# Interleaving the tile map's small VectorE operations, moving one shared-expert product, and summing batch 6 in PSUM

**Profile.** One profiled execution on the slowest core, in us unless ns is written; L12 is line 12 of the kernel. 1 busy time (PEld: TensorE's weight loads), 2 busy tenths in 40 slices (PEclk: granted clock), 3 DMA queues, 4 the chain that ended last, 5 costly groups with the idle time before them and its releaser, 6 DMA issues.

```text
span 370.1 us, 8284 instructions
## 1 busy us (share of the span) xinstructions
PE 361.3 (98%) x2582; PEld 329.5 (89%) x2582; DVE 270.9 (73%) x816; ACT 233.3 (63%) x487; POOL 224.3 (61%) x270
## 2 busy tenths in 40 slices
PE   7999999999999999999999899999999999999995
PEld 6889898898988889898888899999999998888884
DVE  4877597878879787877697976786777545346994
ACT  3774948749395693936556358999998766422230
POOL 3312516677667666765778765777777767716251
PEclk9999999999999999999999999999999999999999
DMA  6998993541807236682669948866665595669994
GB/s 204 392 309 231 275 387 158 191 182 38 309 27 277 94 128 242 222 320 85 259 216 288 337 158 259 274 200 188 194 216 179 182 293 197 238 255 413 415 414 159
DMA packets 44566, 86.98 MB, mean 235 GB/s; under 512 B 6634, under 2 KB 31343, under 8 KB 42737
## 3 DMA queue, kind: packets, MB, share of 16 engines
q1 hardware_dynamic: 36560, 68.02, 53.7%
q0 software_dynamic: 6864, 16.93, 12.4%
q10 hardware_dynamic: 1104, 1.58, 1.3%
HBM read 48.19 MB, written 42.40 MB: 245 GB/s over the span
## 4 chain that ended last, share of the span: by engine, by line
PE 89%; DVE 4%; DMA 3%; ACT 2%; issue 1%; POOL 1%; ACTq 0%; POOLq 0%; DVEq 0%
PE bank L1588 71%; PE bank L1895 4%; PE bank L1777 3%; PE bank L1595 3%; DMA y_by_token<-cy,dest 2%; PE bank L1733 2%; DMA wk<-in_L_attn_Wk 1%; PE bank L1637 1%; PE bank L1635 1%; ACT cy L984 1%; PE bank L1645 1%; PE bank L1944 1%; POOL y_by_token L735 1%; PE bank L1712 1%; DVE cxT_lo L1024 0%
## 5 line engine op out<-in xcount | busy, mean ns | idle before, releaser
L735 POOL DMA_INDIRECT y_by_token<-cy,dest x79 | 79.1, 1001 | 30.1 <-issue 16.6
L665 POOL DMA_INDIRECT rows_by_expert<-xn,slot x56 | 55.4, 990 | 18.8 <-issue 18.8
L790 ACT ACTIVATE xn<-x,shift,rstd 128x256 f32 (+1 forms) x56 | 29.1, 591 | 36.9 <-POOL shift L646 36.9
L984 ACT ACTIVATE cy<-bank,gate 128x256 f32<-128x256 f32 x79 | 31.0, 475 | 6.3 <-PE bank L1588 2.4
L1588 PE MATMUL bank<-v_hi,pT_hi 128*128 128x256 f32 x112 | 32.3, 288 | 0.0
L1588 PE MATMUL bank<-v_lo,pT_hi 128*128 128x256 f32 x112 | 31.7, 283 | 0.0
L1588 PE MATMUL bank<-v_hi,pT_lo 128*128 128x256 f32 x112 | 31.6, 282 | 0.0
L912 ACT ACTIVATE dh<-bank 128x512 f32<-128x512 f32 x14 | 8.4, 597 | 30.8 <-PE bank L1588 30.8
L1050 DVE TENSOR_REDUCE neg_max<-bank 128x1 f32<-128x512 f32 x32 | 21.4, 688 | 7.9 <-PE bank L1588 7.8
L1024 DVE TENSOR_TENSOR cxT_lo<-bank,cxT_hi 128x512 fp32r<-128x512 f32 x40 | 25.7, 683 | 1.8 <-ACT cxT_hi L771 1.6
L1588 PE MATMUL bank<-xT_hi,q_hi 128*128 128x512 f32 x64 | 25.5, 399 | 0.0
(11 more groups left out here) (317 smaller groups left out, 1279.9 us busy)
## 6 DMA issues: line engine op xcount, KB each, us to landing
cx<-rows_by_expert SPq DMA_DIRECT2D x76, 130.0 KB
y<-y_by_token SPq DMA_DIRECT2D x16, 512.0 KB, 11.0
we_hi_dram<-we_hi_part SPq DMA_DIRECT2D x7, 768.0 KB, 4.4
x_dram<-x SPq DMA_DIRECT2D x8, 512.0 KB, 3.3
x<-in_L_attn_x SPq DMA_DIRECT2D x7, 512.0 KB, 7.4
x2T_dram<-x2T_a SPq DMA_DIRECT2D x3, 1024.0 KB
we_hi<-we_hi_dram SPq DMA_DIRECT2D x1, 3072.0 KB, 11.0
rows_by_expert<-pads SPq DMA_DIRECT2D x1, 2080.0 KB
```

Of the source, the lines that this page charges most:

```text
L665: g.indirect_dma_start(rows_by_expert, bass.IndirectOffsetOnAxis(ap=slot[par][:, c:c + 1], axis=0), xn2_of(i, par)[:, c % NT, :], None).th ...
L735: g.indirect_dma_start(y_by_token, bass.IndirectOffsetOnAxis(ap=dest[m][:, s:s + 1], axis=0), cy[m % 2][:, s, :], None, bounds_check=2 * T ...
L790: last = a.activation(dst[:, j, 0:D], src, ACT.Identity, bias=shift[k][:, j:j + 1], scale=rstd[k][:, j:j + 1])
L984: a.activation(cy[m % 2][:, s, :], bank[6 + s // 2][:, s % 2 * D:(s % 2 + 1) * D], ACT.Copy, scale=gate[m][:, s:s + 1]).then_inc(S["cyr"], 1)
```

**Timings so far.**

| what | value |
|---|---|
| time, median of 3 runs | 373.68 us (371.66 to 374.21) |
| the profiled execution: its own time, its span | 371.93 us, 370.1 us |
| busy in the span: TensorE, VectorE, ScalarE, GpSimd | 361.3, 270.9, 233.3, 224.3 us |
| granted TensorE clock | 1.00 (0.95 in the last 17 us) |
| TensorE busy in 200 to 210, 210 to 220, 220 to 300, 300 to 315 us | 9.15, 9.72, 79.96, 14.47 us |
| gate product of batch 2 (12 matmuls), start to the next instruction's start | 313.32 to 314.72 us |
| last addition of VectorE ends; span ends | 366.03 us; 370.1 us |

**Computes.**

```python
x = x + attn(layernorm(x))                # 8 batches of 512 rows, width 256, softmax attention
xf = layernorm(x).reshape(4096, 256)
shared = silu(xf @ Sg) * (xf @ Su) @ Sd   # shared expert, hidden width 256
probs = softmax(xf @ Wr)                  # 16 experts
topk_p, topk_i = top_k(probs, 2)
for each expert e:                        # hidden width 128, c = weight of expert e for the row
    acc += (silu(xf @ Wg[e]) * (xf @ Wu[e]) @ Wd[e]) * c[:, None]
out = x + acc + shared                    # all float32
```

**Modification.**

- The functions `map_counts`, `map_slots` and `map_tiles` are gone. Their operations stand singly or in twos between the large operations of the first quad (halves of `c_x`, `add_early`, `c_mul`, and the parts of `c_gate`). Where each small operation waited for the one ahead of it (`chained`), one large operation now stands in between before the wait (`settled`). No operation is added or dropped.
- In the last quad's step, the gate product of batch 2 on TensorE stands ahead of `c_dn(q - 1)` instead of behind it.
- For batch 6, the sum of the two expert outputs (made by GpSimd) was added to the residual in SBUF in the middle of `hidden(7)`, and the shared expert's output later (`shared_rows(6)`). Now, after `hidden(7)`, it is added to the shared output in its two PSUM banks, and these to the residual. Its store is in two halves. GpSimd's addition for batch 7 no longer waits for batch 6's.

```diff
-            c_x(0)
-            map_counts()
-            c_gate(0, 0)
-            add_early(0)
-            map_slots()
+            front_map()
             quads(dve, c_step)
...
+            def front_map():
+                after(v_.tensor_tensor(count[:, :], next_row[:, :], region_start[:, :], ALU.subtract))
+                c_x(0, halves=[0])
+                settled()
+                after(v_.tensor_scalar(count_i[:, :], count[:, :], -1.0, 0.0, ALU.add, ALU.max))
+                c_x(0, halves=[1])
+                settled()
+                after(v_.tensor_scalar(pairs_i[:, :], count_i[:, :], P.bit_length(), None, ALU.logical_shift_right))
+                after(v_.tensor_scalar(tiles_i[:, :], count_i[:, :], P.bit_length() - 1, None, ALU.logical_shift_right))
+                add_early(0, halves=[0])
+                settled()
+                after(v_.tensor_copy(pairs_of[:, :], pairs_i[:, :]))
+                after(v_.tensor_copy(tiles_of[:, :], tiles_i[:, :]))
+                add_early(0, halves=[1])
+                settled()
+                after(v_.tensor_tensor_scan(pair_scan[:, :], ones_e[:, :], pairs_of[:, :], 0.0, ALU.mult, ALU.add))
+                gate_pick(0, 0)
...
+            def c_step_first(q, m):
+                settled()
+                after(v_.tensor_tensor_scan(single_end[:, :], ones_e[:, :], singles_of[:, :], 0.0, ALU.mult, ALU.add))
+                after(v_.scalar_tensor_tensor(units[:, :], singles_of[:, :], in_single[:, 0:1], units[:, :], ALU.mult,
+                                              ALU.add))
+                c_mul(q, halves=[0])
+                settled()
+                after(v_.scalar_tensor_tensor(ends[:, :], single_end[:, :], in_single[:, 0:1], ends[:, :], ALU.mult,
+                                              ALU.add))
+                c_mul(q, halves=[1])
+                settled()
+                after(v_.tensor_scalar(passed[:, :], ends[:, :], slot_no[:, 0:1], None, ALU.is_le))
+                c_x(q + 1, halves=[0])
...
+            def add_summed_in_banks(b, summed, turn):
+                dve.wait_ge(S["y_summed"], summed)
+                for m in range(2):
+                    dve.wait_ge(S["ddn"], 2 * b + m + 1)
+                    v_.tensor_tensor(down_banks(b)[m][:, :],
+                                     y[0][:, b, 2 * m:2 * m + 2, :].rearrange("p j d -> p (j d)"),
+                                     down_banks(b)[m][:, :], ALU.add).then_inc(S["y_banked"], 1)
+                dve.wait_ge(S[f"res_in{b}"], 16)
+                for m in range(2):
+                    dve.wait_ge(S["y_banked"], 4 * turn + 1 + m)
+                    rows = res[b][:, 2 * m:2 * m + 2, :].rearrange("p j d -> p (j d)")
+                    v_.tensor_tensor(rows, down_banks(b)[m][:, :], rows, ALU.add).then_inc(S[["y_half", "dsum"][m]], 1)
...
-            hidden(7, lambda: add_summed(6, 4))
-            dve.wait_ge(S["y_added"], 4)
-            shared_rows(6)
+            hidden(7)
+            add_summed_in_banks(6, 4, 2)
...
+                if last:
+                    d_gu(EARLY, 0, parts=[0])
                 if not first:
                     c_dn(q - 1)
-                if last:
-                    d_gu(EARLY, 0, parts=[0])
```

More of the change, by code:

```diff
@@ L563, in store_final, with store_half @@
                     sp.wait_ge(S["y_first"], 1)
-                elif b in (1, 2, 3, 6):
-                    sp.wait_ge(S["y_added"], [1, 2, 3, 6].index(b) + 1)
-                if b >= 4:
+                elif b < 4:
+                    sp.wait_ge(S["y_added"], b)
+                else:
                     sp.wait_ge(S["dsum"], b + 1)
                 sp.dma_start(out_v[ORDER[b]], res[b].rearrange("p j d -> p (j d)")).then_inc(S["out_done"], 16)
+            def store_half(b, m):
+                if m == 0:
+                    sp.wait_ge(S["y_half"], 2)
+                else:
+                    sp.wait_ge(S["dsum"], b + 1)
+                sp.dma_start(out_v[ORDER[b]][:, 2 * m * D:(2 * m + 2) * D],
+                             res[b][:, 2 * m:2 * m + 2, :].rearrange("p j d -> p (j d)")).then_inc(S["out_done"], 16)
             sp.wait_ge(S["c_out0"], 32 * QUADS)
@@ L583, in _ @@
             load_y(B // 2 + 3)
-            for b in [0, 1, 2, 4, 3, 5, 6]:
+            for b in [0, 1, 2, 4, 3, 5]:
                 store_final(b)
+            for m in range(2):
+                store_half(6, m)
             for j in range(0, NT, 2):
                 store_last_rows(sp, j)
-            sp.wait_ge(S["out_done"], 16 * (B - 1 + NT))
+            sp.wait_ge(S["out_done"], 16 * (B + NT))
         @block.gpsimd
@@ L761, in _ @@
             sum_rows(7)
-            pool.wait_ge(S["y_added"], 4)
             add_sum(7, 5, "y_last")
@@ L1270, in d_h, with add_shared @@
                     lo(dh_of(b)[1][:, f, :], dh_at(b, f), dh_of(b)[0][:, f, :], "dhl")
-            def add_shared(b, to):
-                for m in range(2):
+            def add_shared(b, to, halves=(0, 1)):
+                for m in halves:
                     dve.wait_ge(S["ddn"], 2 * b + m + 1)
@@ L1277, in add_shared, with add_early @@
                     last = v_.tensor_tensor(rows, down_banks(b)[m][:, :], rows, ALU.add)
[L1278 to L1282, removed]
+                if 1 in halves:
+                    last.then_inc(S["dsum"], 1)
+            def add_early(b, halves=(0, 1)):
+                if 0 in halves:
+                    dve.wait_ge(S[f"res_in{b}"], 16)
+                add_shared(b, res[b], halves)
             batches(dve, step)
@@ L1345, in _ @@
             made = [3]
[L1347 to L1351, removed]
             def after(instruction):
@@ L1355, in after @@
                 made[0] += 1
[L1357 to L1400, removed]
@@ L1402, in map_read, with settled @@
+            def settled():
+                dve.wait_ge(S["map_step"], made[0])
             def map_read():
@@ L1406, in map_read, with c_x @@
                 v_.tensor_copy(tile_expert[:, :], bank[5][:, 2 * REST:3 * REST]).then_inc(S["map_ready"], 1)
-            def c_x(q):
-                for h in range(2):
+            def c_x(q, halves=(0, 1)):
+                for h in halves:
                     dve.wait_ge(S["cxh"], 2 * q + h + 1)
@@ L1412, in c_x, with c_mul @@
                        cxT_hi[:, 4 * h:4 * h + 4, :].rearrange("p k t -> p (k t)"), "cxl")
-            def c_mul(q, last=False):
-                for h in range(2):
+            def c_mul(q, last=False, halves=(0, 1)):
+                for h in halves:
                     if h and paired(q + 1):
@@ L1446, in c_h, with gate_pick @@
                    chT_hi[:, 0:tiles, :].rearrange("p s t -> p (s t)"), "chl")
-            def c_gate(q, m):
+            def gate_pick(q, m):
                 rows = gathered(q, m)[0]
@@ L1467, in c_gate, with gate_dest @@
                 v_.tensor_tensor(best_of, chosen, expert, ALU.is_equal).then_inc(S["cbest"], 1)
+            def gate_dest(q, m):
+                rows = gathered(q, m)[0]
                 dve.wait_ge(S["cbest"], q + 1)
@@ L1472, in c_gate, with gate_max @@
                     .then_inc(S["cdest"], 1)
+            def gate_max(q, m):
+                rows = gathered(q, m)[0]
                 dve.wait_ge(S["cdest"], 2 * q + 2)
@@ L1476, in c_gate @@
                     .then_inc(S["cgate"], 1)
+            def c_gate(q, m):
+                gate_pick(q, m)
+                gate_dest(q, m)
+                gate_max(q, m)
+            def front_map():
[15 more added lines that the diff above has]
+                gate_pick(0, 0)
+                dve.wait_ge(S["pool_step"], 21)
+                settled()
+                after(v_.tensor_scalar(pair_end[:, 1:E + 1], pair_scan[:, :], float(PAIRS), None, ALU.min))
+                gate_dest(0, 0)
+                settled()
+                after(v_.tensor_tensor(taken[:, :], pair_end[:, 1:E + 1], pair_end[:, 0:E], ALU.subtract))
+                after(v_.tensor_scalar(ends[:, :], pair_end[:, 1:E + 1], in_pair[:, 0:1], None, ALU.mult))
+                gate_max(0, 0)
+                settled()
+                after(v_.scalar_tensor_tensor(singles_of[:, :], taken[:, :], -2.0, tiles_of[:, :], ALU.mult, ALU.add))
+                after(v_.tensor_scalar(units[:, :], taken[:, :], in_pair[:, 0:1], None, ALU.mult))
@@ new lines, in c_step_first @@
+            def c_step_first(q, m):
+                settled()
+                after(v_.tensor_tensor_scan(single_end[:, :], ones_e[:, :], singles_of[:, :], 0.0, ALU.mult, ALU.add))
+                after(v_.scalar_tensor_tensor(units[:, :], singles_of[:, :], in_single[:, 0:1], units[:, :], ALU.mult,
+                                              ALU.add))
+                c_mul(q, halves=[0])
+                settled()
+                after(v_.scalar_tensor_tensor(ends[:, :], single_end[:, :], in_single[:, 0:1], ends[:, :], ALU.mult,
+                                              ALU.add))
+                c_mul(q, halves=[1])
```

(51 more changed lines are left out.)

**Forecast.** The prediction took TensorE, busy 361.3 of 370.1 us, as the bound. First quad 1.1, gate product 0.3, end -0.5 summed to 0.9 us less; it forecast 372.6 us, range 370.6 to 374.2.

**Outcome.** The edit hardly moved the run time (-0.43%).

| | before | after |
|---|---|---|
| median of 22 runs each | 373.01 us (371.66 to 375.66) | 371.47 us (369.22 to 373.45) |
| ratio, 95% interval | | 0.9957 [0.9941, 0.9973] |
| the profiled execution: time, span | 371.93, 370.1 us | 373.45, 371.6 us |
| TensorE, VectorE, GpSimd busy in the span | 361.3, 270.9, 224.3 us | 361.5, 268.4, 225.8 us |

The change takes 0.43% (1.6 us) off.

A forecast was written before the change was run, and what follows sets the result against it.

The forecast's parts named there:

- The time, within 1%, in the range: Whole kernel: 372.6 us predicted, range 370.6 to 374.2; chance 0.88 of staying within 1%.
- sum of three parts: Whole kernel: 1.1 (first quad) + 0.3 (last quad) - 0.5 (end) = 0.9 us less.
- the end, put at a loss of 0.5 us: After TensorE's last product: VectorE's last rows finish about 366.5 instead of 366.03, batch 6's store starts later; costs 0.5 us.
- the first quad, put at 1.1: First quad: TensorE's waits of 0.9 us (hidden product) and 0.2 us (next quad's low half) both go.
- the gate product, put at 0.3: Last quad: gate product fills TensorE's 0.5 us wait but pushes the down product back 0.9 us; 0.3 us counted.
- TensorE is busy for 361.3 of 370.1 us, so the change can only win what TensorE waits for and what lies behind its last product: Whole kernel: with TensorE's waits short, only those waits and the stretch after its last product can be won.
- The four VectorE operations: Between last hidden half and last rows: VectorE's work grows from two operations (1.28 us) to four (2.48 us).
- the start of the hidden product, set at 1.5 us earlier: First quad, VectorE: with small operations dealt out, the hidden product starts about 1.5 us earlier.

**Why the prediction was right and where it was wrong.**

**The main cause.** The kernel ends when GpSimd closes (its DRAIN at the block's end is done), 9.8 us after its last addition starts (2.4 us of addition, 7.2 us of closing, 0.2 us of the last semaphores): 360.27 to 370.1 before, 361.80 to 371.6 after. Ahead of this addition GpSimd sums batch 7, and then waited 1.25 us for VectorE's addition of batch 6. The change drops this wait, so that the stretch from sum to addition falls from 3.64 to 2.55 us, 1.1 us of the measured 1.6. The chain ahead of the sum did not get shorter: from SyncE's first load of the expert outputs, which waits until the scatters have landed, to that sum it took 29.5 us before and 29.6 after. From that load to the span's end it took 42.8 to 43.2 us in three traces with the wait (the kernel before, and with only the map's part or only the gate product changed) and 41.7 to 42.2 us in four without it (the whole change, batch 6's sum alone, the change without the map's part, and the change with ScalarE's transfers issued by SyncE). With batch 6's sum in PSUM and this wait dropped, and nothing else changed, the kernel took 372.42 us against 372.79 (ratio 0.9976 [0.9953, 0.9999]). In the changed kernel, with only GpSimd's last addition held back (1.0 us in the trace), the ratio to before rose from 0.9957 to 0.9995; with this addition left out it fell to 0.9926, and the last store's landing ended the kernel. Dropping the wait with batch 6's sum left in SBUF was not run, so whether the gain needs the sum in PSUM is open.

**The time, within 1%, in the range: right.** Forecast were 372.6 us and a gain of 0.9 us, measured 371.47 us and 1.6. (The 372.6 does not follow from the 0.9: 373.68 less 0.9 is 372.8, and the median of 22 runs less 0.9 is 372.1.) That the sum of three parts came near is in part luck: the end, put at a loss of 0.5 us, brought about 0.9, the first quad, put at 1.1, about 0.5 to 0.7, and the gate product, put at 0.3, nothing that the runs show.

**"TensorE is busy for 361.3 of 370.1 us, so the change can only win what TensorE waits for and what lies behind its last product": wrong, the step that failed.** At the end the bound is the chain of late transfers and GpSimd: the expert outputs of batch 7 land, GpSimd sums and adds them, and closes. Its last addition began 5.3 us before TensorE's last product was done (360.27 and 365.58), and what lies behind that product did not shrink: 4.5 us before, 4.7 after. The profile's chain of waits ended with VectorE's last addition at 366.03 and showed nothing of the 4.1 us to the span's end; the closing instructions show it, with SyncE through at 368.3 and GpSimd at 369.9.

**The end would cost 0.5 us: wrong, also in sign.** The four VectorE operations came as counted (2.48 us, 363.65 to 366.13), but VectorE's end fell back by only 0.1 us against TensorE's (0.57 us behind it instead of 0.45), because the last rows then ran back to back. The cost did come at the stores: the last one landed 3.3 us behind TensorE's last product instead of 2.7. But that was still 1.2 us before GpSimd was done closing, so it did not count. That GpSimd would start its last addition sooner was in the diff, and the sum has no term for it.

**Why the dropped wait was so long.** VectorE's addition of batch 6 has both inputs in SBUF, and GpSimd's sum of batch 7 ran beside it. It took 1.82 us in the profile before and 2.63 us in that of the kernel with the gate product alone moved, and ended 1.09 and 1.08 us after GpSimd's sum; with GpSimd made to wait it took 1.22 us. The additions with PSUM banks as an input take their 0.64 us each (1.28 us for two, from 363.65 in the trace after) though GpSimd works until 364.20; with GpSimd's last addition held back, two of them ran from 361.35 to 362.63, wholly beside it (360.83 to 363.23), and took 1.28 us; with GpSimd idle, its last addition left out, the two take 1.28 us as well. The Trainium skill, "SBUF — State Buffer", section "Who interferes with whom", states that a VectorE instruction with two SBUF inputs contends with a GpSimd instruction that reads SBUF, and that one with at most one SBUF input, outside the two-port modes, does not. The traces agree on both. Taking that collision away without freeing GpSimd is no gain: with GpSimd's sum held until VectorE's addition is done, the kernel took 374.38 us against 373.58 (ratio 1.0027 [1.0006, 1.0048]).

**The first quad would give 1.1 us: right in mechanism, too large.** The term to correct is the start of the hidden product, set at 1.5 us earlier: from TensorE's first transposes it came 0.65 us earlier (7.65 us after them instead of 8.30), and the stretch to the second quad's hidden transposes fell from 15.10 to 14.60 us, 14.21 with this part alone. VectorE was ready, but ScalarE was still issuing four transfers, in this trace until 7.2 us after TensorE's first transposes (6.6 before). In two more traces that hold these operations, those of the changed kernel with GpSimd's last addition held back and left out, the stretch was 14.3 us. So 0.5 to 0.9 us of the 1.1 came. With the four transfers moved to SyncE the stretch is 13.61 us, so the 1.1 us were there to be had, and more; in the single run of that kernel TensorE then waited 1.1 us for gathered rows. In time the part is worth about 0.5 to 0.7 us: alone 0.9987 [0.9968, 1.0006], and with the rest of the change but without it 0.9977 [0.9951, 1.0003] against 0.9957. These intervals overlap, so its size stays open, and whether it has any effect alone is not shown by the times. That it reaches the end through earlier scatters and so earlier loads of the expert outputs is argued, not shown: the time the scatters take varies by more than the gain from one execution to the next (ScalarE waited 2.4 us for their landing in the profile before and 5.0 us in that after; from TensorE's first transposes to the first load of the expert outputs it took 124.3 to 128.0 us in the ten traces).

**The gate product would give 0.3 us: not found.** Alone it measured 1.0009 [0.9987, 1.0030]. It only moved the wait, from the last but one down product (0.5 us before) to the last one (0.37 us); in the profile after, 0.36 us stand there as well.

**What to carry to other kernels.**

Ask first what ends the span: compare the last landing of a store, the last operation of each engine and the closing instructions with the span's end. An engine that has little to do in the last stage, and whose last operation lies well before the end, can still set it; here the cheapest gain was to let GpSimd do its last operation sooner, and leaving that operation out showed 1.2 us more. When small operations are dealt out between large ones on one engine, look at what the other engines do in that stretch: the next bound, here ScalarE's issuing of transfers, takes part of the gain.

**What was not expected of the hardware.**

- GpSimd's closing DRAIN lasted 9.62 to 9.65 us from the start of its last operation in all ten traces, 7.2 us beyond that operation, whether it was the sum or the addition. VectorE's took 0.46 to 0.67 us, ScalarE's 0.15, TensorE's 2.2 to 2.3 and SyncE's 0.007 us.
- A VectorE addition of 1.22 us (128x1024, both inputs in SBUF) did almost none of its work while GpSimd summed batch 7: it ended 1.08 to 1.09 us after that sum, in three traces (kernel before, map alone, gate product alone).
- Issuing four transfers held ScalarE for 3.0 to 4.3 us in the first quad of the nine traces that have them (204.37 to 207.84 before, 204.64 to 208.89 after), in which its silu had to wait.
